# Gathers of the first two tiles gated by the one-hot products

## The diff under test

The gathers of the first two tiles are ten groups. So far all ten were issued one after the other without a wait. Now the first three are, and each of the other seven waits until the one-hot product of one more table is done; the last of them waits for the last product.

```diff
+GROUPS_AHEAD = 2 * NGR - NOH
...
-            for t, g in ALL_GROUPS:
+            for n, (t, g) in enumerate(ALL_GROUPS):
                 if t >= 2:
                     wait_look_full(pool, ("group", t - 2, g))
+                elif n >= GROUPS_AHEAD:
+                    wait_late_full(pool, ("table", n - GROUPS_AHEAD))
                 for s in GROUPS[g]:
                     f = GATHERED[s]
                     pool.indirect_dma_start(
```

## The program it belongs to

```python
e = jnp.stack([tbl_0[ids[:, 0]], ..., tbl_25[ids[:, 25]]], axis=1)      # 512 x 26 x 128
combined = jnp.concatenate([dense[:, None, :], e], axis=1)              # 512 x 27 x 128
interactions = jnp.einsum('bfd,bgd->bfg', combined, combined)
z = jnp.concatenate([dense, interactions[:, iu, ju]], axis=1)           # upper triangle, 351 pairs
h = jnp.concatenate([z, dense], axis=1)                                 # 512 x 607
h = jnp.maximum(h @ W_top1 + b_top1, 0.0)                               # 512
h = jnp.maximum(h @ W_top2 + b_top2, 0.0)                               # 256
y = h @ W_top3                                                          # 1
```

## The kernel as it stood

| | us |
|---|---|
| median of 3 runs | 180.93 (178.6 to 180.95) |
| profiled execution, its own time | 176.61 |
| span of its profile | 174.9 |
| TensorE busy (matmul) | 109.4 (63%) |
| ScalarE busy | 63.9 (37%) |
| VectorE busy | 62.9 (36%) |
| GpSimd busy | 80.1 (46%) |

### Its profile

How to read it: one execution, slowest core, us unless ns; L and a number is a source line. 1 busy time by engine, 2 the same in 40 slices (tenths; PEclk the granted TensorE clock), 3 DMA queues, 4 the chain that set the end, 5 groups by cost and what they waited for, 6 DMA issues and landing times.

```text
span 174.9 us, 1866 instructions
## 1 busy us (share of the span) xinstructions
PE 109.4 (63%) x694; PEld 95.7 (55%) x694; DVE 62.9 (36%) x119; ACT 63.9 (37%) x112; POOL 80.1 (46%) x84
## 2 busy tenths in 40 slices
PE   6359724997742920000599400798796979897795
PEld 6247513775522710000599300798695967797692
DVE  5081656774463120000355001156614532144430
ACT  0473179688465400000633103035541342134422
POOL 1787877777777777775287774600000000000000
PEclk9956995799996596555559955589999999999999
DMA  3956447559952121212012121100000000000000
GB/s 95 250 180 187 150 157 171 190 164 245 241 174 78 45 60 45 60 45 60 0 34 60 47 58 45 30 15 0 4 0 0 0 0 4 0 0 4 0 0 0
DMA packets 5738, 12.67 MB, mean 72 GB/s; under 512 B 1849, under 2 KB 2361, under 8 KB 5602
## 3 DMA queue, kind: packets, MB, share of 16 engines
q1 hardware_dynamic: 3010, 7.26, 14.2%
q0 software_dynamic: 2432, 4.99, 11.1%
q10 hardware_dynamic: 288, 0.32, 0.8%
HBM read 12.55 MB, written 0.00 MB: 72 GB/s over the span
## 4 chain that ended last, share of the span: by engine, by line
PE 38%; DMA 18%; another core or an unknown queue 15%; issue 13%; ACT 11%; DVE 3%; SPq 0%; ACTq 0%; DVEq 0%
PE gram L416 19%; DMA table<-in_tbl 13%; DMA ids<-in_ids_bcast 4%; ACT eT L587 3%; PE look L396 3%; PE gram L432 3%; PE late L450 2%; PE late L451 2%; PE late L452 2%; ACT onehot L607 2%; ACT distance L603 2%; ACT table_hi L587 2%; PE look L488 1%; PE late L506 1%
## 5 line engine op out<-in xcount | busy, mean ns | idle before, releaser
L341 POOL DMA_INDIRECT e_rows<-in_tbl,idx x76 | 79.3, 1044 | 32.6 <-issue 22.3
L416 PE MATMUL gram<-eT 128*123 128x104 f32 x256 | 33.8, 296 | 37.3 <-ACT eT L587 22.6
L416 PEld LDWEIGHTS gram<-eT 128*123 128x123 f32 x256 | 32.9, 214 | 38.1 <-ACT eT L587 22.8
L386 PE MATMUL late<-onehot,table_hi 125*128 125x512 f32 x56 | 26.9, 481 | 19.2 <-issue 7.4
L386 PEld LDWEIGHTS late<-onehot,table_hi 125*128 125x128 f32 x56 | 13.0, 233 | 24.7 <-issue 8.9
L387 PE MATMUL late<-onehot,table_lo 125*128 125x512 f32 x56 | 25.5, 455 | 0.0
L587 ACT ACTIVATE dots<-gram 32x208 f32<-32x208 f32 x32 | 10.7, 334 | 37.7 <-PE gram L416 23.0
L729 DVE TENSOR_SCALAR onehot<-ids,row_of_partition 125x512 fp32r<-125x512 int32 x42 | 18.7, 493 | 12.8 <-DMA ids<-in_ids_bcast 5.5
L564 DVE COPY dots<-gram 32x208 f32<-32x208 f32 (+1 forms) x32 | 12.0, 376 | 30.1 <-PE gram L416 15.6
L556 DVE COPY eT<-look 128x512 f32<-128x512 f32 (+1 forms) x12 | 7.9, 660 | 36.8 <-remote 29.9
L587 ACT ACTIVATE eT<-late 128x512 f32<-128x512 f32 x7 | 7.3, 1048 | 22.9 <-remote 22.9
(11 more groups left out here) (49 smaller groups left out, 108.9 us busy)
## 6 DMA issues: line engine op xcount, KB each, us to landing
table<-in_tbl SPq DMA_DIRECT2D x6, 500.0 KB
ids<-in_ids_bcast SPq DMA_DIRECT2D x6, 256.0 KB
w_raw<-in_w SPq DMA_DIRECT2D x1, 1280.0 KB
e_rows<-in_tbl,idx POOLq DMA_INDIRECT x76
w_raw<-in_w SPq DMA_DIRECT2D x1, 512.0 KB
table<-in_tbl SPq DMA_DIRECT2D x2, 250.0 KB
ids<-in_ids_bcast ACTq DMA_DIRECT2D x1, 256.0 KB
x_rows<-in_dense SPq DMA_DIRECT2D x1, 256.0 KB
```

Source lines behind the costliest of these rows:

```text
L341: pool.indirect_dma_start(out=e_rows[:, t % 2, s, :], out_offset=None, in_=tables[f][:, :], in_offset=bass.IndirectOffsetOnAxis(ap=idx[:, ...
L386: pe.matmul(bank, table_hi[0:KP, i % 2, c, :], hot, start=c == 0, stop=False)
L416: last = pe.matmul(gram[0:ROWS_OUT, n % 2, q, 0:QUADS * NG_COL], eT_flat[:, b * SLOTS:b * SLOTS + ROWS_OUT], eT[:, b:b + QUADS, 0:NG_COL], ...
```

## Measured

The edit cost 1.3% of the run time.

| | before | after |
|---|---|---|
| median of 10 runs, us | 178.9 (176.44 to 180.95) | 180.21 (178.84 to 185.94) |
| ratio to before, 95% interval | | 1.0129 [1.0068, 1.0191] |
| span of the profile, us | 174.9 | 179.7 |
| pair products of tile 0 start, us | 85.03 | 61.15 |
| GpSimd's long run of gathers ends (before: ahead of its last three gathers, after: for good), us | 107.34 | 112.23 |

The change made the kernel 1.3% slower: 0.0129 x 178.9 = 2.3 us. The medians are those of all ten runs, while the ratio compares only the runs within 1.5% of each kernel's fastest. The two profiled executions (176.61 and 181.42 us) differ by 4.8 us, more than the ratio gives. The first standstill is gone, and almost 24 us are gained with it; all of it is lost again before the pairs are transposed.

A forecast was written before the change was run, and what follows sets the result against it. TensorE was taken to be held while GpSimd issues gathers without a pause; the first standstill's 22 us are gained and lost again in the second, which ends 2 us later: 180.9 + 2 = about 182 us, range 157 to 188.

The forecast's parts named there:

- first standstill: After the last one-hot product TensorE, ScalarE and VectorE stand still, ScalarE from 61.0 to 83.95 us; pauses before 62 us can cure it.
- second standstill: GpSimd stops again at 107.3 us, TensorE goes on at 110.47; if held there again, the 22 us gained are lost.
- served only while no gather is being issued: Reading of both idle times: something TensorE needs is supplied only when GpSimd issues no gather; the trace doesn't name it.
- Code, or the delivery of signals: The two candidates for what TensorE lacks while gathers are issued: its code, or the delivery of its signals.
- The gates for groups 4 and 5 hardly bind, the later ones do: Gates on the gathers: little waiting at groups 4 and 5; the group starting at 54.15 us waits until 62, 8 us later.
- The unbroken run ends 2.2 us later, and the kernel is 2 us slower: Gathers without a pause end at 109.5 instead of 107.3 us; TensorE goes on 2 us later, total 180.9 + 2 = about 182.
- 38 gathers up to the point where GpSimd now stops: After 62 us, 38 gathers of 1.25 us (47.5 us) follow without a pause: 62 + 47.5 = 109.5 us.
- The strongest other side: Pauses also let TensorE past the second point; 15 to 30 us fall away, about 160 us; faster by over 2%: 0.38.
- the second point: Where TensorE was held again before the change, until it went on at 110.47 us after GpSimd's stop at 107.3 us.
- The range of 157 to 188 us: Around the forecast 182 us; chances 0.38 faster by over 2%, 0.37 within 2%, 0.25 slower by over 2%.

## Looking back

### Why the prediction was right, and where it was not

The main cause of the measured outcome (1.3% slower, 2.3 us): while GpSimd issues gathers back to back, TensorE's signals reach the other engines late, after the change by up to 27 us, and its matmuls come at about one in 2.8 us. What the change gained in front, 24 us at the start of the pair products, was therefore held up again until the gathers were over. With the 38 gathers of the last two tiles left out the kernel took 133.6 us, so it isn't TensorE's own program that holds it. With a pause of 16 us put into these gathers it took 0.978 [0.972, 0.984] of the time before, though the last gather ended some 14 us later, so it isn't the arrival of the rows either.

Why the kernel became a little slower, and not just no faster, is shown in part only. The change moved the end of the unbroken run of gathers from 107.3 to 112.2 us, 4.9 us, and the transposition of the first half's pairs started 4.8 us later (125.90 in place of 121.10 us), as did the end of the profile (179.7 in place of 174.9 us). That the two agree so well is in part luck. After the run's end TensorE went on with the pair products 7.0 us later where it had been 3.1 (3.9 us lost), but it had only half of tile 1's pair products left (4.0 us gained); and the timed runs differ by 2.3 us, not by 4.8. With GpSimd stopped again after 73 of the 76 gathers, as it was before the change, the timed runs took 0.988 [0.977, 0.9986] of the time before, where the change alone takes 1.013 [1.007, 1.019]. That speaks for the run's end, but the one trace of that kernel (180.25 us) has the run end at 106.8 us and the awaited signal come only 6.2 us after it, where it was 2.4 us before the change. What sets this lag, 2.1 to 6.4 us in the traces, is open.

- *The first standstill is cured* (TensorE, ScalarE and VectorE idle from 62 to 84 us before the change). Right. ScalarE's copy of the last product ran at 60.07 us in place of 83.95. The reason given, pauses in the stream of gathers, isn't shown: with the gate that makes the longest pause (4.4 us at 31 to 35 us) and no other, the standstill came back, to 88.1 us, while four other kernels with all the gates made no pause before 60 us but this one, of 2.9 to 4.0 us, and had no first standstill.
- *The gain is lost in the second standstill* (before the change from 98 to 110 us). Right for the sum, not for the place. The pair products of tile 0 start 23.9 us earlier, and nothing of that is left at 121 us. But TensorE was not held ahead of the pair products of tile 1 until the gathers ended: it got past that point at 87.42 us and was slowed inside them.
- *What TensorE needs is "served only while no gather is being issued".* Too strict. It is slowed, not stopped: in the kernel before, signals went on coming between 64 and 84 us, one in 0.7 to 4.9 us, and after the change matmuls came one in 2.8 us.
- *Code, or the delivery of signals.* It is the signals that account for the standstills; for the crawl itself the trace shows no cause. Code is unlikely: in the trace of the kernel after, packets of 16 KB, which I take for TensorE's program, start at 36.3, 67.0, 127.1, 144.7 and 165.1 us and take 0.9 to 1.3 us each, so none falls into the crawl from 92 to 116 us. The Trainium skill ("Runtime: NRT & Kernel Launch", section "Instruction fetch mechanics") states that a sequencer fetches the next 16 KiB block over a DMA queue of its own while it runs the current one; the trace agrees, with five packets of 16 KB on the instruction queue.
- *The gates for groups 4 and 5 hardly bind, the later ones do.* Right for the first half: group 4 didn't wait and group 5 for 0.71 us. Of the later five only two bound, those of group 6 (5.12 us) and of group 10 (1.36 us). Group 10 started at 60.31 us, 6.2 us later than before, where 8 had been forecast.
- *The unbroken run ends 2.2 us later, and the kernel is 2 us slower.* Right in direction, and close in the timed runs (2.3 us by the ratio); in the profile the run ended 4.9 us later. The mis-sized step is "38 gathers up to the point where GpSimd now stops": GpSimd no longer stops there. The group it used to wait for had been transposed at 70.5 us and signalled at 86.7 us, so the last three gathers, 3 x 1.25 = 3.75 us, belong to the run as well. Against them stands the start, 60.31 in place of 62 us; some gathers took longer than 1.25 us, and the 41 together end at 112.2 us in place of the 109.5 forecast.
- *The strongest other side, 160 us with TensorE past the second point.* Its condition came true, its gain didn't. TensorE got past the point at 87.42 us and was then slowed in the middle of the pair products of tile 1, because the gathers still had 25 us to go.
- *The range of 157 to 188 us.* It is wide, and the largest chance, 0.38, stood on faster by over 2%, so the measured time within 2% (0.37) is a weak confirmation.

Still open is what in a gather holds TensorE. With rows of 16 values in place of 128 in the last two tiles the kernel took 180.65 us, with 32 rows in place of 128 it took 183.33 us, so neither the bytes nor the number of rows set the holding. What is left is the issuing itself, or something done once for each of a gather's 32 packets. All times here are of executions that left the profiler's records; whether these records share the way of the signals could not be tried. The Trainium skill ("NOTIFIC — the notification-queue block", section "Overflow: three behaviours, one of which stalls the engine") states that the block which writes such records holds back its producers when it is full inside; no run here shows whether that happened.

### What to carry to other kernels

When several engines go on at one moment after an idle time that ends with an unnamed releaser, set the time at which the awaited semaphore was raised beside the end of the work that raises it: if the signal is late, look for what runs beside it, here a stream of small gathers. Before you gate such a stream, work out where its last unbroken stretch ends, and which waits inside it the change takes away; a wait that looks like a loss (2.7 us of GpSimd before the change) may be what lets the others catch up. And when two differences in a pair of traces agree, add up the stretches behind them: here 3.9 us lost and 4.0 us gained stood between the two. Here a pause in the middle of the long run was worth more than the gates ahead of it: the stream stopped for 16 us between tiles 2 and 3 gave 0.978 of the time before, the gates alone 1.013.

### What the runs showed of the hardware that was not expected

- While GpSimd issues gathers, TensorE's signals and matmuls can come late without any data between them: signals up to 27 us late after the change (44 us in the trace of the kernel with the stop ahead of its last three gathers), and matmuls one in 2.8 us where sixteen of them take 2 us at full rate. It takes a while to build up (after the change TensorE ran at full rate from 61 to 72 us beside the gathers) and goes away 2 to 8 us after the gathers stop.
- A gather's issue takes 0.94 us for 128 rows and 0.86 us for 32. The Trainium skill ("Perfetto Trace Analysis", section "DMA Instruction — SWDGE (GPSIMD)") states that the record of such an instruction ends with the last descriptor written, not with the data moved. The trace agrees so far: an eighth of the bytes left the 0.94 us as they were.
- The granted clock was low with it: 0.50 (the level of 1.2 GHz) from 92 to 116 us, while TensorE crawls, and 1.00 (2.4 GHz) through the whole of the second half with the late gathers left out.
